# Three small reorderings in a two-layer kernel: one rounding, one sum and the last block

**Profile.** How to read it: one execution, slowest core, us unless ns; L and a number is a source line. 1 busy time by engine, 2 the same in 40 slices (tenths; PEclk the granted TensorE clock), 3 DMA queues, 4 the chain that set the end, 5 groups by cost and what they waited for, 6 DMA issues and landing times.

```text
span 785.4 us, 10561 instructions
## 1 busy us (share of the span) xinstructions
PE 775.7 (99%) x3981; PEld 658.1 (84%) x3981; DVE 520.3 (66%) x624; ACT 216.0 (28%) x254; POOL 81.4 (10%) x54
## 2 busy tenths in 40 slices
PE   7999999999999999999999999999999999999998
PEld 6898888888888999978888888888888888888886
DVE  4966853543545679977777769777755896555552
ACT  4741110010010114143333336333333831111110
POOL 3250623223223000000000000000000000000000
PEclk9999999999999999999999999999999999999999
DMA  8969654563585795535553042488852854444441
GB/s 233 301 211 272 183 124 113 124 151 102 126 196 166 189 301 162 151 102 142 140 141 94 27 188 80 136 239 234 235 201 80 310 198 161 161 160 163 170 170 59
DMA packets 90515, 131.46 MB, mean 167 GB/s; under 512 B 10696, under 2 KB 69944, under 8 KB 87792
## 3 DMA queue, kind: packets, MB, share of 16 engines
q1 hardware_dynamic: 87552, 129.67, 54.9%
q10 hardware_dynamic: 2752, 1.12, 0.6%
q0 software_dynamic: 176, 0.21, 0.1%
HBM read 79.24 MB, written 51.72 MB: 167 GB/s over the span
## 4 chain that ended last, share of the span: by engine, by line
PE 93%; DMA 3%; DVE 1%; SPq 1%; ACT 1%; issue 1%; DVEq 0%
PE ps L1879 38%; PE ps L1620 37%; PE ps L1939 18%; DMA raw<-in_L_ffn_kernel 2%; DMA h_f<-h_scratch 1%; DVE wk_lo L1079 1%; SPq L398 0%; ACT wk_hi L815 0%; DVE res L1549 0%; ACT w_s_hi L898 0%; DVE w_a_lo L1282 0%; SPq L393 0%; DVE w_s_lo L1272 0%; DVE y_f L1130 0%; DVE hs_f L1518 0%
## 5 line engine op out<-in xcount | busy, mean ns | idle before, releaser
L1879 PE MATMUL ps<-cr,w_s_hi 128*128 128x512 f32 x512 | 157.7, 389 | 0.0
L1879 PE MATMUL ps<-cr,w_a_hi 128*128 128x512 f32 x384 | 118.5, 390 | 1.1 <-DVE s L1401 1.1
L1879 PEld LDWEIGHTS ps<-cr,w_s_hi 128*128 128x128 f32 x512 | 96.1, 188 | 20.0
L1879 PE MATMUL ps<-cr,w_s_lo 128*128 128x512 f32 x256 | 99.6, 389 | 0.0
L1879 PEld LDWEIGHTS ps<-cr,w_a_hi 128*128 128x128 f32 x384 | 71.9, 188 | 16.4 <-issue 1.5
L1620 PE MATMUL ps<-wk_hi,y_hi 128*128 128x512 f32 x256 | 80.4, 395 | 0.6 <-DVE wk_lo L1079 0.4
L1620 PE MATMUL ps<-wk_lo,y_hi 128*128 128x512 f32 x256 | 79.0, 390 | 0.0
L1620 PE MATMUL ps<-wk_hi,y_lo 128*128 128x512 f32 x256 | 78.8, 389 | 0.0
L1162 DVE TENSOR_TENSOR x_t<-ps,x_t 128x1024 f32<-128x1024 f32 x16 | 19.5, 1223 | 88.1 <-PE ps L1620 88.1
L749 POOL TENSOR_TENSOR x_t<-x_in,f_bias 128x1024 f32<-128x1024 f32 x16 | 61.6, 3847 | 143.4 <-DMA x_scratch<-x_t 97.0
L1879 PE MATMUL ps<-cr,w_a_lo 128*128 128x512 f32 x192 | 74.7, 389 | 0.0
(11 more groups left out here) (185 smaller groups left out, 1247.7 us busy)
## 6 DMA issues: line engine op xcount, KB each, us to landing
x_scratch<-x_t SPq DMA_DIRECT2D x128, 64.5 KB, 2.6
x<-x_scratch SPq DMA_DIRECT2D x16, 516.0 KB, 4.9
x_in<-in_x SPq DMA_DIRECT2D x16, 512.0 KB, 6.0
r_scratch<-r_t SPq DMA_DIRECT2D x16, 512.0 KB, 3.4
h_scratch<-s SPq DMA_DIRECT2D x32, 256.0 KB, 2.4
h_f<-h_scratch SPq DMA_DIRECT2D x8, 1024.0 KB, 6.0
res<-r_scratch SPq DMA_DIRECT2D x16, 512.0 KB, 5.0
raw<-in_L_ffn_w SPq DMA_DIRECT2D x56, 128.0 KB, 4.4
```

The lines of the kernel that those rows point to most:

```text
L1879: last = pe.matmul(o, l, r, start=first and q == 0 and n == 0, stop=q == 3 and n == 2, skip_group_check=True)
```

**Old kernel.**

| | before |
|---|---|
| median time, us | 786.55 |
| profiled execution, us | 787.26 |
| its span, us | 785.4 |
| TensorE (PE) busy | 775.7 us, 99% |
| VectorE (DVE) busy | 520.3 us, 66% |
| ScalarE (ACT) busy | 216.0 us, 28% |
| granted TensorE clock | 1.00 |
| span 322.50 to 342.96 (gate, first unit): PE busy | 19.37 of 20.46 us |
| span 342.96 to 362.00 (gate, second unit): PE busy | 19.04 of 19.04 us |
| span 628.50 to 647.60 (projection, first unit): PE busy | 19.10 of 19.10 us |
| span 647.60 to 666.60 (projection, second unit): PE busy | 18.71 of 19.00 us |

**Reference program.**

```python
def _L1_ffn_ref(x, w12, b12, w3, b3):
    x12 = jnp.einsum('bsk,mk->bsm', x, w12) + b12
    x1, x2 = jnp.split(x12, 2, axis=-1)
    x4 = jax.nn.silu(x1) * x2
    return jnp.einsum('bsm,nm->bsn', x4, w3) + b3
...
x = x + _L0_ffn_ref(_L0_cond_ref(x, ...), ...)
x = x + _L1_ffn_ref(_L1_cond_ref(x, ...), ...)
```

**Change tried.** In ScalarE's program for the gate's first unit, the two roundings of the next unit's weight sums (`s_hi`) stand ahead of the third copy instead of behind it. In VectorE's program for the projection's first unit, the sum `add(0, 0, 4)` stands inside `h_sums`, between its third and its fourth operation. The last block of 128 x 512 is added in two halves of 256 columns and stored in two transfers.

```diff
@@ sync: the last block's stores @@
-            for a, half, n in ((0, 0, 2), (1, 1, 5), (0, 1, 6), (1, 0, 7)):
+            for a, half, n in ((0, 0, 2), (1, 1, 5), (0, 1, 6)):
                 store_block(UNITS - 1, 1, a, half, 7 * (UNITS - 1) + n)
+            for part in range(2):
+                cols = slice(part * HALF // 2, (part + 1) * HALF // 2)
+                sp.wait_ge(out_made, 7 * UNITS + part)
+                sp.dma_start(out_rows[(2 * UNITS - 1) * P:2 * UNITS * P, cols], res[1][:, 1, cols]).then_inc(out_stored[1], 16)
             sp.wait_ge(out_stored[0], 16 * UNITS)
-            sp.wait_ge(out_stored[1], 16 * (UNITS + 2))
+            sp.wait_ge(out_stored[1], 16 * (UNITS + 3))
@@ scalar: gate, first unit @@
             part_copy(0, 1)
-            part_copy(0, 2)
             s_hi(1, 0)
             s_hi(1, 1)
+            part_copy(0, 2)
             silu(0, 0)
@@ vector: h_sums @@
-            def h_sums(u, s):
+            def h_sums(u, s, add_first=None):
...
                 dve.tensor_tensor(s2, s1, a11, ALU.subtract).then_inc(hs_made, 1)
+                if add_first is not None:
+                    add(u - 1, 1 - s, add_first)
                 dve.wait_ge(hs_made, u * 4 + 3)
                 dve.tensor_tensor(s4, a12, s2, ALU.subtract).then_inc(hs_made, 1)
@@ vector: projection, first unit @@
-            h_sums(1, 1)
-            add(0, 0, 4)
+            h_sums(1, 1, 4)
             h_lo_tile0(1, 1)
@@ vector: last unit @@
-            for n in range(7):
+            for n in range(6):
                 add(UNITS - 1, 1, n, 16 * UNITS)
+            dve.wait_ge(o_mm, UNITS * 7)
+            for part in range(2):
+                cols = slice(part * HALF // 2, (part + 1) * HALF // 2)
+                dve.tensor_tensor(res[1][:, 1, cols], bank(OUT_BANK["x"] + 1)[:, cols], res[1][:, 1, cols],
+                                  ALU.add).then_inc(out_made, 1)
```

**Outcome.** Run time stayed within half a per cent, down by 0.16%.

The change took the median from 786.86 us to 786.0 us (21 runs each). The ratio of the times is 0.9984, with a 95% interval of 0.9978 to 0.9990: of 786.9 us that is 1.3 us less (0.8 to 1.7). The medians alone lie 0.9 us apart and the means 1.2 us (787.03 and 785.81). The two profiled executions differ a little more, in span 785.4 against 783.6 us.

The account below looks back on a forecast made before the run. The prediction took TensorE, busy 99% of the span, to bound the kernel. Gains of 1.1 us (gate), 0 (projection) and 0.2 (end) sum to 1.3 us, so 785.25 us, with a range of 784.4 to 786.4.

Parts of the forecast that it names:

- the wait: Gate's first unit: TensorE's whole 1.1 us wait for the second sum of parts goes, and later units keep the gain.
- the last block: End of the kernel: adding and storing the last block in two halves gains 0.2 us.
- The path to it: Gate's first unit: low parts start about 332.7, sum ends near 337.4, before TensorE's idling at 338.8; third copy loses nothing.
- way for this gain to vanish: Gate's first unit: the 1.1 us gain vanishes if the store of the turned weights lands only after 337 us.
- The moved sum in the projection: Projection's first unit: TensorE has no wait there, so moving the sum is worth 0.
- The 0.3 us in the second unit: Projection's second unit: TensorE's 0.3 us wait stands behind a load that the moved sum doesn't touch.
- halving saves about 0.35 us, the second issue and sum cost about 0.15: End of the kernel: the last store carries half of 256 KB, which after the added costs nets 0.2 us gained.
- the time in which data move as about 0.7 us: Last store: of its 2.0 us to landing, the data take some 0.7 us.

**Why the prediction was right.**

The prediction gave 785.25 us, 1.3 us less than before. The measured ratio of 0.9984 (0.9978 to 0.9990) is 1.3 us less, and the median is 786.0 us. (It started from 786.55, the median of three runs; that of 21 is 786.86.) It also gave 0.70 to a difference within 0.2%. That the sum fits so well is partly luck: the wait was worth 0.28 us more than predicted (1.38 in place of 1.1), the last block 0.28 us less (a loss of 0.08 in place of a gain of 0.2), and the two errors cancel.

Where the time went, by the unrounded times of each kernel's trace, in us. Gate: its first matmul to the projection's first. Projection: from there to the end of the last matmul. End: from there to the end of the span.

| kernel | gate | projection | end |
|---|---|---|---|
| before | 306.12 | 153.85 | 3.21 |
| the whole change | 304.74 | 153.74 | 3.28 |
| roundings moved, nothing else | 304.74 | 153.31 | 3.21 |
| moved sum and last block in two, without the roundings | 306.10 | 153.41 | 3.29 |
| one of VectorE's sums in the gate moved, nothing else | 304.74 | 153.47 | 3.21 |
| half of the last block not stored | 306.10 | 153.85 | 3.06 |

**The main cause.** The gain is a wait of TensorE in the gate's first unit that is gone. The unit's last product needs the second sum of parts; VectorE made that sum only at 339.09 us, behind the low parts of the next unit's weights, and VectorE had idled 2.39 us ahead of those, because ScalarE rounded the weight sums only after its third copy. With the two roundings alone moved ahead of that copy, and nothing else changed, the kernel took 785.83 us beside 787.01, ratio 0.9984, the same as the whole change; the first unit fell from 20.47 to 19.10 us, with TensorE busy throughout.

**The path to it: right.** The prediction had the low parts start about 332.7 and the sum end near 337.4, ahead of the 338.8 at which TensorE had fallen idle, and the third copy unharmed. In the trace after, which runs 0.38 us ahead from the kernel's start on, they are at 332.22 and 336.90, and the copy starts at 333.05. Another cure confirms what TensorE waited for: with ScalarE's order kept and the sum alone moved ahead of two of the low parts, the kernel took 785.64 us, ratio 0.9983, though VectorE still idled its 2.39 us for the rounding. The prediction's way for this gain to vanish, a store of the turned weights that lands only after 337 us, didn't arise: before, the store was issued at 325.5 us and landed 4.9 us later.

**Its size: 1.1 us was too small; it measured 1.37 in the unit and 1.38 over the gate.** The prediction took the idle time that the list of waits gives. That counts from the modelled end of a matmul of 0.39 us, while in a stream the next one starts 0.23 us after the last. Start to start, the gap was 1.48 us before and 0.23 after, so 1.25 us, and the twelve matmuls from the wait on took 0.13 us longer than in the stream, 1.38 together, at a granted clock of 1.00 throughout. By the Trainium skill, page "TensorE: Matmul & The Clock Gate", section "Step-by-step: what each phase is for", one matmul's drain overlaps the next one's fill, so that matmuls in a stream cost only their columns and one alone costs more. The trace agrees as far as it can: starts lie 0.23 us apart in the stream, where the profile gives one matmul 0.39 us, but that end is modelled; what is measured is the 1.25 us from start to start beside the 1.09 listed.

**The moved sum in the projection: worth 0, as predicted.** It starts 0.8 us earlier in its unit (643.04 to 640.48, where the end of the unit moved from 647.60 to 645.85), and TensorE waited for nothing in that unit before or after. The 0.3 us in the second unit stands behind a load of hidden rows, as predicted, and VectorE's sums that follow it. Such a wait of 0.2 to 0.3 us shows in the projection before, after, and with half the last block left out, in different units, and none in the other three traces, with or without the moved sum. So the projection's 153.31 to 153.85 us don't go with the moved sum: with it 153.74 and 153.41, without it 153.85, 153.85, 153.47 and 153.31.

**The last block in two: a gain of 0.2 us was wrong; it lost 0.08.** This is the step that failed: "halving saves about 0.35 us, the second issue and sum cost about 0.15". From the last matmul's end to the end of the span it was 3.21 us in the three kernels with one last store, and 3.28 and 3.29 in the two with it in halves. The cost was a little less than predicted: the second store is issued 0.11 us later behind the last matmul than the single one was (0.85 against 0.74 us), of which the two sums take 0.07 (they end 0.76 us after they start, against 0.69 for one). The saving was not there: the second store of 128 KB, which ends the kernel, took 1.96 us from issue to landing, the one of 256 KB 2.00. With no other store just ahead, 128 KB took 1.85, and with half the last block not stored at all the span still ended 3.06 us after the last matmul, so 0.15 us is all that halving could bring. The prediction took the time in which data move as about 0.7 us, which none of its rows show, and took half of it as saved. In the trace a store of 256 KB has 0.83 us from issue to its first data, 0.82 of data and 0.35 from the last data to the landing; the single one of 128 KB has 0.83, 0.52 and 0.50. The data are indeed 0.30 us shorter, but half of that is lost again behind them. The rest of the change alone, with the roundings where they were, took 787.07 us beside 787.01, ratio 1.0002 (0.9993 to 1.0011).

**What is still open.** The runs resolve about 0.1% (0.7 us), so that a loss or gain of 0.1 us in the last block can't be told from nothing by the times; that it isn't a gain rests on the traces. The moment at which the gate starts differs by 1.2 us between the six traces (322.11 to 323.30), nearly as much as the whole gain, and why stays open; so does why a small wait comes up in the projection in some traces and not in others, as each kernel has one trace, and why the landing follows the data of a 128 KB store by 0.50 us and those of a 256 KB one by 0.35.

**What to carry to other kernels.**

Where the bounding engine has one single wait, follow the releaser back through its engine's order: work for the next unit that stands ahead of a result needed now was the cause here, and moving either one cured it. Price such a wait from start to start of the bounding engine's instructions, against the same two places where it doesn't wait; the listed idle time left out 0.28 us of 1.38 here. Before splitting a last store, ask whether a store of half the size lands earlier at all: here it was 0.15 us of 2.0 by itself and 0.04 right behind another store, and the later issue, 0.11 us, ate it.

**What the hardware showed that was not expected.**

A store of 128 rows of 1 KB landed only 0.15 us sooner than one of 2 KB rows (1.85 against 2.00 us), although its data moved in 0.5 us against 0.8. The busy share of the DMA engines in 40 slices (tenths), first the last store of the kernel before, 782.9 to 785 us (slices of 0.05 us), then the half block stored alone, 784 to 786 us (0.05 us):

```profile
DMA  0000000000000000079799896998964100000000
```
```profile
DMA  0000000000015999999620000000000000000000
```

In the kernel after, the two halves' data run one behind the other, as the DMA part of the trace shows between 781.15 and 783.6 us, in 40 slices of 0.06 us (busy tenths, then GB/s):

```profile
DMA  0000000038999974479999820000000000000000
GB/s 0 0 0 0 0 0 0 0 117 284 368 318 334 351 218 134 134 268 334 351 368 334 268 84 17 0 0 0 0 0 0 0 0 0 0 0 0 0 0 0
```

Both bursts together last from 781.64 to 782.68, about 1.0 us, where the single store's data took about 0.8 us before. They begin earlier, and so the data of the two halves end 2.3 us behind the last matmul and those of the one store 2.4 us; but the last landing came 0.50 us behind its data in two stores and 0.35 in one.
